# Delta rule on one Trainium2 core: chunk products with the four heads on tiles of their own, operands laid by head, and a new walk

## What was changed

The products of `b_u` and `b_p` change places. Head h now reads (for `b_u`) partitions 32h to 32h+31 and writes, in both, output columns 32h to 32h+31, and the heads take turns from one product to the next; the four sequences lie side by side in 128 elements of a row instead of 16 products in 512. So the inverses are loaded by head (`b_xt`), and the right-hand sides, which lay by token, are written to DRAM (`b_rs`) and read back by head (`b_rl`), one transfer out and four in for each group. The subtraction of `b_p` becomes one VectorE operation on 128 partitions by 128 elements instead of 32 by 512. u must still be laid by token in slot 14: it is moved by four copies of 32 by 128 elements, two on VectorE (heads 2 and 3) and, behind them for the second, two on ScalarE (heads 0 and 1), instead of one ScalarE copy of 32 by 512. The number of products and their sizes stay. Four semaphores of the transfers of a group become one that counts on. ORDER is another walk over the same steps with the new ones in it, from its first line to its last; of its lines the diff shows a few in which the delta rule of groups 1 to 3 runs. For groups 0 to 3, 6 and 7 the words `a_load` in it issue nothing.

```diff
@@ -36,88 +36,101 @@
 ORDER = """
...
-b_xo/2 b_x.0-2/3 b_p.2/1 b_at/1 b_oF/0 b_u.3/1 b_us/1 b_r.0/0 b_u.0/2 b_x.3/3 b_r.1/0 b_x.4-37/3 b_p.0/2 b_x.38-39/3
-b_o/1 b_lg/0 b_u.1/2 b_x.40-52/3 b_lt/0 b_oT/1 b_p.1/2 b_x.53-61/3 b_xo/3 b_w/0 b_mx.0-3/0 b_u.2/2 b_p.2/2 b_at/2
...
+b_x.9/3 b_x.60/2 b_x.10/3 b_x.61/2 b_oT/0 b_x.11-12/3 b_u.2/1 b_x.13-14/3 b_oF/0 b_x.15-19/3 b_xo/2 b_rs/2 b_p.2/1
+b_xt/2 b_x.20-22/3 b_at/1 b_x.23/3 b_u.3/1 b_x.24-25/3 b_r.0/0 a_load/3 b_x.26/3 b_us/1 b_x.27-33/3 b_o/1 b_x.34-36/3
+b_rl/2 b_u.0/2 b_x.37-40/3 a_load/6 b_x.41-42/3 b_r.1/0 b_x.43-50/3 b_p.0/2 b_x.51/3 b_oT/1 b_x.52/3 b_u.1/2
...
 """
@@ -297,7 +310,7 @@
         return at
 
 
-    n_var, n_norm = rank(STATS), rank(NORMED)
+    n_var, n_norm, n_half = rank(STATS), rank(NORMED), rank(("b_u",))
 
     nth = {g_: i_ + 1 for i_, g_ in enumerate(FIRST_LAYER)}
 
@@ -363,6 +376,14 @@
         for p_ in parts:
             own.wait_ge(sem("ld_" + p_), 16)
 
+    CHUNKED = {"diagonals": 4, "triangles": 6, "inverses": 8, "turned": 12}
+
+    def chunks(g):
+        return sem(f"chunks{g % NA}"), 16
+
+    def chunked(own, g, what):
+        own.wait_ge(sem(f"chunks{g % NA}"), 16 * (g // NA * CHUNKED["turned"] + CHUNKED[what]))
+
     MADE = {"s_a": 1, "s_m": 2, "s_f": 3, "s_b1": 4, "s_b2": 5, "s_g1": 6}
     made = sem("weights_made")
 
@@ -438,13 +459,13 @@
             for c in range(4):
                 r_ = slice(CH * c, CH * c + CH)
                 dst = dram["kk"][g].rearrange("(q c) (j i) -> c j q i", c=4, i=CH)[c]
-                e.dma_start(dst, kkg[r_, :, r_]).then_inc(sem(f"ag_out{a}"), 16)
+                e.dma_start(dst, kkg[r_, :, r_]).then_inc(*chunks(g))
 
         def b_sol(g, k):
             a = g % NA
-            o.wait_ge(sem(f"ag_out{a}"), 64 * (g // NA + 1))
+            chunked(o, g, "diagonals")
             for h in range(2):
-                e.dma_start(slot(g, 13, 2)[64 * h:64 * h + 64], dram["kk"][g]).then_inc(sem(f"a_in{a}"), 16)
+                e.dma_start(slot(g, 13, 2)[64 * h:64 * h + 64], dram["kk"][g]).then_inc(*chunks(g))
 
         def b_xo(g, k):
             a = g % NA
@@ -452,12 +473,29 @@
             o.wait_ge(sem("solved"), g + 1)
             for h in range(2):
                 dst = dram["xt"][g].rearrange("q (m h i) -> h q m i", h=2, i=CH)[h]
-                e.dma_start(dst, x[64 * h:64 * h + 64]).then_inc(sem(f"x_out{a}"), 16)
-            o.wait_ge(sem(f"x_out{a}"), 32 * (g // NA + 1))
-            for c in range(4):
-                src = dram["xt"][g].rearrange("(q c) (m i) -> c m q i", c=4, i=CH)[c]
-                dst = slot(g, 13)[CH * c:CH * c + CH].rearrange("m (q i) -> m q i", q=NP)
-                e.dma_start(dst, src).then_inc(sem(f"xt_in{a}"), 16)
+                e.dma_start(dst, x[64 * h:64 * h + 64]).then_inc(*chunks(g))
+
+        def b_xt(g, k):
+            a = g % NA
+            chunked(o, g, "inverses")
+            by_head = dram["xt"][g].rearrange("(h n) (m i) -> h m n i", h=NH, i=CH)
+            for h in range(NH):
+                e.dma_start(slot(g, 13)[CH * h:CH * h + CH].rearrange("m (n i) -> m n i", i=CH), by_head[h]).then_inc(*chunks(g))
+
+        def b_rs(g, k):
+            a = g % NA
+            kept = dram["kk"][g].rearrange("q (h m) -> (q h) m", h=2)
+            o.wait_ge(sem("rhs_made"), g + 1)
+            e.dma_start(kept, slot(g, 14)).then_inc(sem(f"rhs{a}"), 16)
+
+        def b_rl(g, k):
+            a = g % NA
+            o.wait_ge(sem(f"rhs{a}"), 80 * (g // NA) + 16)
+            chunked(o, g, "inverses")
+            by_head = dram["kk"][g].rearrange("q (h m) -> (q h) m", h=2).rearrange("(c i) (h m) -> h i c m", c=4, h=NH)
+            for h in range(NH):
+                e.dma_start(slot(g, 12)[CH * h:CH * h + CH].rearrange("i (c m) -> i c m", c=4), by_head[h]).then_inc(
+                    sem(f"rhs{a}"), 16)
 
         def b_ms(g, k):
             a = g % NA
@@ -470,7 +508,7 @@
             e.dma_start(out[g * GB:g * GB + GB].rearrange("b t f -> t b f"), b4(slot(g, 0))).then_inc(
                 sem(f"out{a}"), 16)
 
-        steps = dict(c_park=c_park, f_load=f_load, b_sh=b_sh, b_ag=b_ag, b_sol=b_sol, b_xo=b_xo, b_ms=b_ms, g_out=g_out)
+        steps = dict(c_park=c_park, f_load=f_load, b_sh=b_sh, b_ag=b_ag, b_sol=b_sol, b_xo=b_xo, b_xt=b_xt, b_rs=b_rs, b_rl=b_rl, b_ms=b_ms, g_out=g_out)
         load("l0a")
         a_load(0, 0)
         load("const", 0, 2 * P)
@@ -905,21 +943,25 @@
             got("b_u", g, "s", k)
             f = begin("b_p", g, "s", k)
             kkt = slot(g, 8, 4).rearrange("p (q t) -> p q t", q=NP)
-            for q in range(NP):
-                m = e.matmul(hd(f.ap)[CH * c:CH * c + CH, q, :], kkt[0:CH * c, q, CH * c:CH * c + CH],
-                             hd(slot(g, 14))[0:CH * c, q, :], start=True, stop=True)
+            for b in range(GB):
+                for h in range(NH):
+                    q = h * GB + b
+                    m = e.matmul(f.ap[CH * h:CH * h + CH, DH * b:DH * b + DH], kkt[0:CH * c, q, CH * c:CH * c + CH],
+                                 hd(slot(g, 14))[0:CH * c, q, :], start=True, stop=True)
             m.then_inc(f.filled, 1)
 
         def b_u(g, k):
-            c, r_ = k, slice(CH * k, CH * k + CH)
-            o.wait_ge(sem(f"xt_in{g % NA}"), 64 * (g // NA + 1))
-            o.wait_ge(sem("rhs_made"), g + 1)
+            c = k
+            chunked(o, g, "turned")
+            o.wait_ge(sem(f"rhs{g % NA}"), 80 * (g // NA + 1))
             if c:
                 got("b_p", g, "s", c - 1)
             f = begin("b_u", g, "s", c)
-            src = hd(slot(g, 12 if c else 14))
-            for q in range(NP):
-                m = e.matmul(hd(f.ap)[r_, q, :], hd(slot(g, 13))[r_, q, :], src[r_, q, :], start=True, stop=True)
+            for b in range(GB):
+                for h in range(NH):
+                    h_, n = slice(CH * h, CH * h + CH), b * 4 + c
+                    m = e.matmul(f.ap[h_, DH * b:DH * b + DH], hd(slot(g, 13))[h_, n, :], hd(slot(g, 12))[h_, c * GB + b, :],
+                                 start=True, stop=True)
             m.then_inc(f.filled, 1)
 
         def b_at(g, k):
@@ -1533,7 +1575,7 @@
             nm, ni = k // 2 + 1, CH - 1 - k
             tmp = small[g]["sol_t"][:, 0:nm * ni].rearrange("p (m i) -> p m i", m=nm)
             if k == 0 and not second:
-                o.wait_ge(sem(f"a_in{g % NA}"), 32 * (g // NA + 1))
+                chunked(o, g, "triangles")
                 e.tensor_copy(slot(g, 12), wt("const", "unit_rows")).then_inc(*o.link())
                 solving[g] = o.n
             o.wait_ge(o.done, solving[g])
@@ -1557,9 +1599,15 @@
                 sem("rhs_made"), 1)
 
         def b_p(g, k):
-            c, r_ = k + 1, slice(CH * k + CH, CH * k + 2 * CH)
-            f = full("b_p", g, "s", k)
-            e.tensor_tensor(slot(g, 12)[r_], slot(g, 14)[r_], f.ap[r_], ALU.subtract).then_inc(f.emptied, 1)
+            f, rest = full("b_p", g, "s", k), slot(g, 12)[:, P * (k + 1):P * (k + 2)]
+            e.tensor_tensor(rest, rest, f.ap[:, 0:P], ALU.subtract).then_inc(f.emptied, 1)
+
+        def b_u(g, k):
+
+            f, r_ = full("b_u", g, "s", k), slice(CH * k, CH * k + CH)
+            for h in range(NH // 2, NH):
+                m = e.tensor_copy(slot(g, 14)[r_, part(h)], f.ap[CH * h:CH * h + CH, 0:P])
+            m.then_inc(sem("u_halves"), 1)
 
         def b_at(g, k):
             for h in range(NH):
@@ -1734,7 +1782,7 @@
                      a_s0=a_s0, a_ga=a_ga, a_kt=a_kt, a_err=a_err, a_c=a_c, a_out=a_out,
                      x_sc=x_sc, x_ex=x_ex, x_pv=x_pv, c_sc=c_sc, c_ex=c_ex, c_pv=c_pv,                      c_w1=c_w1, c_ft=c_ft, c_fa=c_fa, f_hid=f_hid, f_lt=f_lt, f_mu=f_mu, f_cnt=f_cnt,
                      f_gl=f_gl, f_e=f_e, f_out=f_out, b_q=b_q, b_k=b_k, b_v=b_v, b_qn=b_qn,
-                     b_gg=b_gg, b_x=b_x, b_xo=b_xo, b_p=b_p, b_at=b_at, b_us=b_us, b_oT=b_oT, b_lt=b_lt, b_w=b_w,
+                     b_gg=b_gg, b_x=b_x, b_xo=b_xo, b_p=b_p, b_u=b_u, b_at=b_at, b_us=b_us, b_oT=b_oT, b_lt=b_lt, b_w=b_w,
                      b_mx=b_mx, b_ac=b_ac, b_ms=b_ms, b_on=b_on, b_wo=b_wo, y_v=y_v, y_sc=y_sc, y_ex=y_ex,
                      y_pv=y_pv, g_b0=g_b0, g_lg=g_lg, g_h=g_h, s_g4=s_g4,
                      g_b4=g_b4, g_e0=g_e0, g_e1=g_e1, g_e2=g_e2, g_e3=g_e3, g_st=g_st, )
@@ -1976,9 +2024,11 @@
                 m.then_inc(f.emptied, 1)
 
         def b_u(g, k):
-            r_ = slice(CH * k, CH * k + CH)
-            f = full("b_u", g, "s", k)
-            e.activation(slot(g, 14)[r_], f.ap[r_], ACT.Copy).then_inc(f.emptied, 1)
+
+            f, r_ = full("b_u", g, "s", k), slice(CH * k, CH * k + CH)
+            e.activation(slot(g, 14)[r_, part(0)], f.ap[0:CH, 0:P], ACT.Copy)
+            o.wait_ge(sem("u_halves"), n_half["b_u", k, g])
+            e.activation(slot(g, 14)[r_, part(1)], f.ap[CH:2 * CH, 0:P], ACT.Copy).then_inc(f.emptied, 1)
 
         def b_o(g, k):
```

(46 more changed lines are left out.)

76 lines of the change are left out of this document (63 added, 13 removed).

## The computation

```python
A = jnp.einsum('bhncd,bhned->bhnce', kbc, kc)
T = eye + jnp.tril(A, -1)
inv = jax.scipy.linalg.solve_triangular(T, eye, lower=True, unit_diagonal=True)
u = inv @ vc
w = inv @ kbc
def step(S, xs):
    q_i, k_i, u_i, w_i = xs
    att = jnp.where(strict, 0.0, jnp.einsum('bhcd,bhed->bhce', q_i, k_i))
    u_adj = u_i - jnp.einsum('bhck,bhkd->bhcd', w_i, S)
    o = jnp.einsum('bhck,bhkd->bhcd', q_i, S) + att @ u_adj
    S = S + jnp.einsum('bhck,bhcd->bhkd', k_i, u_adj)
    return (S, o)
```

## Baseline

| | before |
|---|---|
| median of 3 runs | 1063.66 us (1056.33 to 2446.21) |
| the profiled execution | 1056.7 us |
| PE busy | 986.0 us (93%) |
| DVE busy | 735.5 us (70%) |
| ACT busy | 667.3 us (63%) |
| POOL busy | 331.7 us (31%) |

### Its profile

The page is one execution under the profiler, slowest core; times in us unless marked ns, Lnnn a source line. Parts: engine busy times, 40 slices in busy tenths (PEclk is TensorE's granted clock), DMA queues, the critical chain, the costliest instruction groups (busy, mean ns, idle before and its releaser), DMA issues.

```text
span 1056.7 us, 21902 instructions
## 1 busy us (share of the span) xinstructions
PE 986.0 (93%) x7958; PEld 642.1 (61%) x7958; DVE 735.5 (70%) x2802; ACT 667.3 (63%) x1508; POOL 331.7 (31%) x720
## 2 busy tenths in 40 slices
PE   7989899999997989999999999999978999999996
...
DVE  2656779788978766557544688887887786857523
ACT  4499998875532224676988777847533335677753
...
PEclk9999999999986879999999999999986999999999
...
DMA packets 71930, 41.23 MB, mean 39 GB/s; under 512 B 52368, under 2 KB 64144, under 8 KB 71568
## 3 DMA queue, kind: packets, MB, share of 16 engines
...
## 4 chain that ended last, share of the span: by engine, by line
PE 48%; DVE 27%; ACT 15%; POOL 4%; issue 3%; DMA 2%; SPq 1%; POOLq 0%; ACTq 0%; DVEq 0%
PE psum L1060 6%; DVE pool L1541 5%; DVE sol_t L1546 4%; PE psum L953 4%; ACT pool L1770 4%; PE psum L521 4%; DVE pool L1490 3%; PE psum L1050 3%; PE psum L883 3%; PE psum L796 2%; PE psum L794 2%; PE psum L822 2%; PE psum L1046 2%; PE psum L1044 2%; PE psum L922 2%
## 5 line engine op out<-in xcount | busy, mean ns | idle before, releaser
L1756 ACT ACTIVATE pool<-psum 128x512 f32<-128x512 f32 x144 | 84.2, 600 | 87.9 <-PE psum L883 38.9
L1770 ACT ACTIVATE pool<-pool,small 128x128 f32<-128x128 f32 x224 | 91.7, 487 | 37.6 <-POOL small L2135 37.5
L521 PE MATMUL psum<-sb_const,pool 128*128 128x128 f32 x672 | 100.0, 283 | 12.2 <-ACT pool L1770 8.1
L2130 POOL TENSOR_SCALAR small<-small 128x4 f32<-128x4 f32 x88 | 22.4, 254 | 272.2 <-DVE small L1132 270.7
L521 PEld LDWEIGHTS psum<-sb_const,pool 128*128 128x128 f32 x672 | 78.2, 144 | 47.7 <-issue 23.4
L883 PE MATMUL psum<-pool,firw 128*32 128x512 f32 (+7 forms) x960 | 105.4, 581 | 0.0
L2133 POOL TENSOR_TENSOR small<-small,minus_half 128x4 f32<-128x4 f32 x88 | 93.3, 1061 | 7.3
L953 PE MATMUL psum<-pool,sb_l1a 128*128 128x512 f32 x192 | 92.3, 634 | 0.7 <-ACT pool L1756 0.7
L1060 PEld LDWEIGHTS psum<-sb_l1f,pool 128*128 128x128 f32 x640 | 78.2, 192 | 14.5 <-issue 12.6
L1060 PE MATMUL psum<-sb_l1f,pool 128*128 128x128 f32 x640 | 83.3, 278 | 0.0
L1363 DVE TENSOR_TENSOR pool<-pool,psum 128x512 f32<-128x512 f32 x80 | 52.6, 680 | 31.3 <-ACT pool L1895 12.9
...
## 6 DMA issues: line engine op xcount, KB each, us to landing
...
```

The lines of the kernel that those rows point to most:

```text
L521: m = e.transpose(f.ap[:, part(b)], src[:, part(b)], ident)
L1756: e.activation(slot(g, i), f.ap, ACT.Copy).then_inc(f.emptied, 1)
L1770: m = e.activation(dst[:, part(b)], src[:, part(b)], ACT.Identity, bias=v["nm"][:, b:b + 1], scale=v["r"][:, b:b + 1])
```

## Forecast, written ahead of the run

TensorE was taken to bound the kernel; 5 us of TensorE, 3 to 6 us of chain and some idle time summed to 10 to 15 us off about 1,060. Predicted: 1049 us, between 1028 and 1073.

## On the chip

Change in run time: -4.5%.

The changed kernel takes 1013.73 us (median of 4 runs, 1012.3 to 1015.29) against 1061.48 us before (with a fourth run of 1059.3 us beside the three above); the ratio is 0.9554, with a 95% interval of 0.9524 to 0.9584. So it is 4.5% faster. The forecast was 1049 us, with a range of 1028 to 1073 us: the direction was right, the size was not.

What follows compares the result with a forecast made beforehand.

Steps and rivals of the forecast that it cites:

- The bound: Whole kernel: TensorE bounds it, busy 93% of the span; less full where the change acts, 8.3 us idle of 53 in groups 0 to 3.
- 34 to 37 ns looks like the pace of issue, whatever the tile: Chunk products on TensorE: a pass cannot go much faster on several tiles, 34 ns for 37.
- The term was put at 5 us: Chunk products on TensorE: 34 for 37 ns over 1,792 passes gives 5 us and no more.
- The subtraction was put at 0.25 us: VectorE: 0.69 us should become about 0.25 us on 128 by 128, 24 times 0.44, about 10.5 us off.
- the VectorE copies at 0.2: Copies of u on VectorE: 64 of some 0.2 us, an estimate, add 13 us.
- ScalarE's at 0.28 to 0.42: Copies of u on ScalarE: 32 of 0.59 us become 64 of 0.28 to 0.42 us, up to 8 us more, engine idle.
- the work on VectorE would about cancel: VectorE: about 10.5 us off by the subtraction, given back by copies of u that add 13 us.
- The copy of u on the chain: Serial chain: each u copy grows by perhaps 0.15 us, each subtraction shrinks by 0.44, about 0.7 us less per group.
- The walk: Order of steps: a walk fitted to the shorter steps may close some idle time; no separate size given.
- the strongest way to the slower side: New transfers and split copies, VectorE's half queued behind solve steps, hold up each group's first product and every chunk: 1085 us.
- the 1085 us given for the case: Time if transfers and split copies hold up the chunks, 28 chunk steps by 1 us; slower by over 2% got 0.14.
- The trip of the right-hand sides: Transfers of each group: it runs beside the trip of the inverses, so it should cost nothing.

## Looking back

### Why the prediction was right in direction and wrong in size

The medians of the eight kernels, with TensorE's busy and idle time in the profiled execution of each (idle is the span less the busy time):

| walk | products | time, us | busy | idle |
|---|---|---|---|---|
| before | before | 1058.34 | 986.0 | 70.7 |
| new | before | 1040.32 | 991.5 | 47.4 |
| new | new layout, heads not in turn | 1023.91 | 964.5 | 57.2 |
| new | new (the change) | 1013.73 | 940.2 | 73.0 |
| new | new, copies on ScalarE alone | 1009.7 | 937.7 | 71.8 |
| before | new layout, heads not in turn | 1089.05 | 972.4 | 114.4 |
| before | new | 1079.54 | 946.3 | 131.1 |
| before | new, copies on ScalarE alone | 1047.17 | 949.5 | 101.2 |

**The main cause.** The passes of the chunk products, 1,792 of them, overlap on TensorE once the four heads have tiles of their own: their busy time fell from 75.6 to 28.1 us, 47.5 us less on the engine that bounds the kernel. A step of 32 passes takes 0.45 us where it took 1.19 at full clock, and 0.65 us where it took 1.91 in stretches with a granted clock of 0.50 (1.2 GHz, the lower level). How much of this reached the time hung on the order of the steps. The new order alone, with the old products, gave 18 us (ratio 0.9815). The whole new layout in the old order cost 21 us (ratio 1.0209), because of the copies of u that go to VectorE: with all copies on ScalarE the same layout in the old order gave 11 us (ratio 0.9869). Layout and order together gave 45 us (1013.73 against 1058.34). With the new order in place the layout was worth 27 us, of which 10 us hang on the heads taking turns and 16 us on the rest of it. Part of the 27 us goes with the clock: three of the four runs of the new order alone were granted 0.948 or 0.949, and the one at 0.958, the clock of the change, took 1032.31 us. At the same clock the layout was worth 19 us and the order 26 us, by that one run.

**The bound.** It was said that TensorE bounds the kernel and that the place of the change is less full than the rest. That holds: TensorE is 93% busy before and after, and the chain goes through it for more of the span (69% after, 48% before). But there its busy time is not the whole bound: with the new layout in the old order it fell by 40 us and the time rose by 21.

**"34 to 37 ns looks like the pace of issue, whatever the tile".** This step failed, and most of the miss in size comes from it. It compared the products on one tile, 37 ns for 32 moving elements, with the products by head that alternate row groups, 37 ns for 128 moving elements, and took equal times for a floor. But those products were already overlapped. A row of the timeline before shows what a pass of 128 moving elements takes on the whole array, where all passes use the same one tile:

```profile
838.34 1.97 PE L521 MATMUL psum<-sb_const,pool 128*128 128x128 f32 x16 [0.28 <-DVE pool L1577]
```

That is 123 ns a pass. A quarter of it, 31 ns, is about what a pass of 32 elements took on one tile, and about what four overlapped passes of 128 elements take each. So both 37 ns read as the time of the moving elements, reached in two ways; that neither was a floor is shown by the change itself. After the change the pace within a step is 8 ns a pass: (0.45 less the 0.19 us of a single pass) over 31 further passes; on one tile it was (1.19 less 0.19) over 31, 32 ns. The term was put at 5 us of TensorE's busy time and measured 47.5 us.

The Trainium skill, page "TensorE: Matmul & The Clock Gate", section "Back-to-back issue gap", gives an issue floor of about 25 ns for matmuls of 1 to 64 moving elements. The 8 ns a pass measured here, 16 ns for the two passes of a product, are under it: for passes on different tiles this floor does not hold, and the measurement decides. The page "TensorEngine Tiling (Array Packing)" of the Trainium skill, section "Key Properties", says that different tiles can load weights and multiply in parallel; the trace agrees, with 0.45 us against 1.19 us.

**VectorE and ScalarE.** The subtraction was put at 0.25 us and measured 0.29, the VectorE copies at 0.2 and measured 0.29, ScalarE's at 0.28 to 0.42 and measured 0.27. The forecast that the work on VectorE would about cancel missed by a little: its busy time rose from 725.6 to 731.4 us in the new order and from 735.5 to 742.9 us in the old one, and is lower after the change only because the new order took some 10 us off. The copy of u on the chain was to grow by 0.15 us a step; it grew by 0.36 us where it was read (0.63 to 0.99 us). In the new order 51 us less of TensorE's busy time (991.5 to 940.2) became only 27 us less of time, as idle time rose from 47.4 to 73.0 us. Of that rise 7.2 us are waits for the copies of u (5.0 to 12.2 us) and 6.5 us waits for the subtraction (5.1 to 11.6 us): with shorter products more of the chain between them stands open. How much of this the longer copy makes is not shown.

**The walk.** The new order of the steps was taken as something that may close a little idle time; this term too was far too small. It is worth 18 us with the old products, 66 us with the new ones (1079.54 to 1013.73), and 37 us with the new ones when all copies are on ScalarE (1047.17 to 1009.7). The danger that the prediction named as the strongest way to the slower side, that VectorE's in-order queue must reach its half of the copies behind solve steps, is real: under the old walk TensorE waited 45.6 us for the copies (10.6 us before) and the kernel took 1079.5 us. That this lies close to the 1085 us given for the case is in part luck: the price was 28 steps by 1 us on top of an almost unchanged TensorE, and the trace has 14 waits of 3.3 us on average, with 40 us less of TensorE's busy time against them. With the copies on ScalarE alone the same walk took 1047.2 us, so VectorE's half cost 32 us there. In the new walk the same edit changed nothing that can be told from noise (1009.7 against 1013.7 us).

**The transfers.** The trip of the right-hand sides was said to cost nothing, as it runs beside that of the inverses. This step failed in the old order: the transfers back are issued behind those of the inverses, and TensorE waited 13.2 us for them ahead of the first product of five groups (9.1 us of it under the name of issue), against 3.2 us for the inverses before. In the kernel after the change one such wait is left:

```profile
766.12 1.90 SPq L497 DMA_DIRECT2D pool<-scratch_kk  x4
...
770.71 0.65 PE L963 MATMUL psum<-pool 32*32 32x32 f32 x32 [2.97 <-issue]
```

The right-hand sides came in at 770.62 us. So there the trip costs TensorE about 3 us, and no wait for a transfer stands ahead of the products when the new order runs with the old ones.

What stays open: how the 16 us of the new layout without alternation divide between its faster products (0.89 us a step), its shorter subtraction and the way they fit this order of steps; no run separates them. Nor is it known why the new order alone ran at the lower clock in three of four runs.
